# Eight-core early-fusion kernel: masks on GpSimd, value bias through Wo, linear features in halves, gate copy on ScalarE, new engine orders

## The chip, the cores and the metric

One Trainium2 chip, all 8 of its cores. Each core runs the same program on its own inputs, with no exchange between cores. The time is the device time in microseconds of the slowest core; several runs are taken and the median is given. The profile is of one execution, on the slowest of the cores.

## The reference, cut to what matters

Four images of 512 tokens and four texts of 77 tokens; two cores share one pair, and each owns half of the rows of the last stage. What is computed, in order:

```python
# image, per batch element: four attention units of width 64 (queries and keys of width 8)
ecg_out = inter_ecg + alpha * intra_ecg;  pcg_out = inter_pcg + gamma * intra_pcg
seq_img = concat([ecg_out, pcg_out], -1)                       # 512 x 128
# text: embedding rows gathered by token id, plus position rows, then 4 layers:
h = layer_norm(x, ln1);  q, k, v = h @ Wq + bq, h @ Wk + bk, h @ Wv + bv
x = x + (softmax(q k^T / 4 + mask) v) @ Wo + bo
x = x + gelu(layer_norm(x, ln2) @ W1 + b1) @ W2 + b2
# image and text joined (589 rows): causal linear attention, with a residual
f = elu(t) + 1          # feature map of queries and keys;  out = f(q) (f(k)^T v), causal, normalised
# then norm, causal softmax attention with l2-normalised q and k, and
# 8 experts with soft gates: y + sum_e gate_e * (gelu(y @ W1_e + b1_e) @ W2_e + b2_e)
```

The weights of a softmax row add up to one, so a bias of `v` goes through the attention unchanged: `(P (v + bv)) Wo = (P v) Wo + bv Wo`.

## The kernel before, in words

Five engines run hand-written instruction streams that meet in semaphores. Each stream is a list of named steps. `image_steps()` gives the order of the image's steps: `project`, 16 units of `scores`/`turned`/`values` (token attention), `lin_*` (linear attention over four tiles of 128 rows), `f_*` (softmax attention). `text_steps()` gives the four text layers (`t_turn1`, `t_project`, `t_scores`, `t_shift_a/b`, `t_turn_a/b`, `t_values`, `t_out`, `t_turn2`, `t_up`, `t_down`) and then the text's rows of the later stages (`x_*`). `expert_steps()` comes last. `TEXT_AFTER` says, engine by engine, behind how many image steps each text step stands, and `run()` merges the lists; each engine then works in that fixed order, whatever is ready. Image and text are two chains that share the engines until `gate`; from `up(0)` on, only the experts are left.

`KEEP_WARM` puts filler matmuls on TensorE ahead of a step, in units of 256 columns of bf16 zeros, where a spare PSUM place was named (`set_spare`).

The places that matter here:

- SyncE issues all loads in one list (`load`), ScalarE those of the token ids and columns; GpSimd gathers the embedding rows by an indirect DMA, drains, and fills its constant tiles.
- `embed` (VectorE) adds the position rows to the gathered rows. `text_mask` (VectorE) makes `identb` and `tmaskb`, which `t_scores` multiplies in. `prepare` (VectorE) makes `fmaskb`, `fmask_tb`, `spread_w` and clears `gT`; it stands behind the last `values` and ahead of `lin_turn`.
- `t_project` (VectorE) spreads the keys into `tkbd` in two parts and, between them, copies `v` plus its bias into `tv`. `t_out` multiplies the context `tcT` with Wo.
- `lin_turn` normalises four tiles into `xl` and turns them; `lin_keys` multiplies keys and queries for all 512 columns; VectorE takes min(t, 0) into `lmin`, ScalarE the exponential of it, and VectorE `max(t, 0) + exp(min(t, 0))` in `lin_features`, which also spreads the first queries into `lqbd`. GpSimd spreads the other three tiles (`lin_scores`).
- In `t_turn1` and `t_turn2` GpSimd first takes the rate (`tx_rs`, a power of -1/2), and then makes `tx_res`.
- `normalise_again` (VectorE) makes `xf`, the normalised input of the softmax attention.
- `spread` multiplies out the gate of an expert, VectorE copies it from PSUM into `gate_b`, and `gate_out` uses it.

Of the kernel before, what the change touches and what calls it, by code (L numbers as in the profile page):

```python
# [13 lines left out]
F32 = mybir.dt.float32  # L14
# [58 lines left out]
def image_steps():  # L73
# [14 lines left out]
    main += [("values", 2 * n - 1), ("prepare", 0)]  # L88
    main += [("lin_turn", 0), ("lin_keys", 0), ("lin_features", 0)] + [("lin_values", i) for i in range(TT)] + [("lin_turn_keys", 0)]
# [9 lines left out]
    main += [("lin_turn_out", TT - 1), ("f_turn", 0), ("lin_project", TT - 1), ("f_kv", 0), ("f_norm", 0), ("f_squares", 0), ("f_turn", 1),  # L99
# [25 lines left out]
def expert_steps():  # L125

    steps = [("gate", 0), ("y", 0), ("gate_split", 0), ("up", 0), ("up", 1), ("gate_turn", 0)]
    for e in range(E):
# [49 lines left out]
def fusion_kernel(nc, A, out_img, out_txt):  # L178
    ctx = ExitStack()
    with ctx:  # L180
# [33 lines left out]
        warm = sb("warm", [P, 512], BF16)  # L214
        identb = sb("identb", [P, P], BF16)
# [148 lines left out]
        for n in ("""in_tok in_tokv in_const in_masks in_idx in_pos in_pad in_mix in_b1 in_cols in_rows0 in_rows in_txth0 in_txtw0 in_txtw1 in_txtw2 in_txtw3 in_lin in_ffn in_w1 in_w2 warm_ready embedded  # L364
                  zeroed
                  projected qk_high k_spread v_copied qk_ready score max_done row_full row_done st_full exp_done pv_full tok_out
                  tok_stat lin_rate lin_norm lt_full lt_done kq_full lin_min lin_exp lk_done lq_done v_full v_done kt_full kt_done qbd a_full masked qbd_first o_full on_done
# [4 lines left out]
                  t_stat t_rate t_norm t_res t_n1 t_h1 t_kv t_q t_qs t_ks t_vs t_s t_sh t_e t_pt t_pTa t_pTb t_pv t_ctx  t_o t_n2 t_h2 t_f1 t_g t_f2  # L372
# [7 lines left out]
            dve="moments normalised minimum features masked divided f_moments f_normalised scaled_features head_queries key_lengths query_lengths keys_normalised f_maximum probs".split(),  # L380
# [18 lines left out]
        def _(sp):  # L399
# [11 lines left out]
            load("in_mix", mix[:, :], A["mix"].partition_broadcast(P))  # L411
            load("in_txtw0", txt_w[:, 0, 4 * D:NTW], A["txt_w"][0][:, 4 * D:NTW])
# [20 lines left out]
        def _(pool):  # L433
# [3 lines left out]
            pool.memset(nothing[:, :], 0.0)  # L437
            pool.memset(v_tok[:, :, :, CH:CH + 1], 1.0)
# [1329 lines left out]
```

## Time and profile before

| | us |
|---|---|
| median of 3 runs | 186.68 (185.66 to 186.71) |
| the profiled execution, its own time | 185.64 |
| its span on the slowest core (core 0) | 183.7 |
| spans of the eight cores | 178.5 to 183.7 |
| TensorE busy | 167.2 (91%), 28.0 of it fillers |
| VectorE, ScalarE, GpSimd busy | 104.6, 72.0, 25.6 |

The span goes from the first to the last instruction of a core; the time of an execution is 1.9 us more than its span here. In the rows below, a timeline row gives start, duration, engine, line, operation, output tile and inputs; what stands in brackets at its end is how long the engine had been idle and who released it. L541 is the helper of all matmuls and L538 of all transposes, so a matmul is known by its tiles. `PEld` is the load of the weights of a matmul. A row `xN` merges N instructions that follow each other.

### The profile page before, as it was taken

Reading aid. Unit: us, or ns where it says so; the run is one execution under the profiler, and the core shown is the slowest. Engines: PE = TensorE matmul, PEld = TensorE weight load, DVE = VectorE, ACT = ScalarE, POOL = GpSimd, SP = SyncE. Lnnn points to the kernel's source line nnn. Section 1 sums busy time; section 2 is a strip of 40 time slices with the busy share of each in tenths; the row PEclk is TensorE's granted clock in tenths of the full one; section 3 lists DMA queues with packets and bytes.
Section 4 is the critical chain, followed back from the end, with each engine's and each line's share of the span. In section 5 each row is a group of like instructions: output and inputs, shape, how many; then the busy total and the mean of one; then the engine's idle time right before and its main releaser. Section 6 shows DMA issues by size and latency. Waiting matters only on the chain.

```text
span 183.7 us, 3067 instructions; the slowest of 8 cores (178.5 to 183.7 us)
## 1 busy us (share of the span) xinstructions
PE 167.2 (91%) x1143; PEld 122.8 (67%) x1143; DVE 104.6 (57%) x284; ACT 72.0 (39%) x147; POOL 25.6 (14%) x56
## 2 busy tenths in 40 slices
PE   7776999999999799699899989999999999999981
PEld 5454688887987345287767677676567677777751
DVE  3278955578405987624776667776854314333342
ACT  2341145734374036280221080224355654555500
POOL 6014002100202102400103211422220000000000
PEclk9999699999999999966999999999999999999997
DMA  4739999970000000000000000000000000000001
GB/s 70 175 87 268 338 337 280 320 280 4 4 2 0 0 4 0 0 0 2 4 0 2 0 4 0 0 2 0 4 0 0 4 0 0 0 4 0 0 0 33
DMA packets 5226, 10.21 MB, mean 56 GB/s; under 512 B 1155, under 2 KB 1988, under 8 KB 5212
## 3 DMA queue, kind: packets, MB, share of 16 engines
q1 hardware_dynamic: 4948, 9.94, 18.0%
q8 instruction: 9, 0.15, 0.3%
q10 hardware_dynamic: 232, 0.04, 0.2%
q0 software_dynamic: 32, 0.04, 0.1%
q14 instruction: 5, 0.04, 0.1%
HBM read 9.87 MB, written 0.15 MB: 55 GB/s over the span
## 4 chain that ended last, share of the span: by engine, by line
PE 66%; DVE 14%; issue 8%; ACT 5%; POOL 3%; DVEq 2%; POOLq 1%
PE ps L541 60%; PE ps L538 6%; ACT L1043 2%; DVE tx_n L1330 1%; POOL tx_rs L461 1%; DVE lqbd L1349 1%; POOLq L448 1%; DVE la L1358 1%; DVE fnm L1435 1%; DVE lo L1371 1%; DVEq L1273 1%; DVE tkbd L1521 0%; DVE tx_st L1236 0%; DVE tx L1564 0%; DVE fp L1446 0%
## 5 line engine op out<-in xcount | busy, mean ns | idle before, releaser
L541 PE MATMUL ps<-warm 128*128 128x252 bf16 (+2 forms) x137 | 28.0, 312 | 1.3 <-POOL warm L434 1.3
L1139 ACT ACTIVATE hid<-ps,cols 128x296 f32<-128x296 f32 x32 | 15.8, 506 | 13.2 <-PE ps L541 13.2
L541 PEld LDWEIGHTS ps<-warm 128*128 128x128 bf16 x137 | 14.0, 108 | 7.0 <-issue 2.5
L541 PE MATMUL ps<-y_all,w 128*128 128x296 f32 x64 | 17.2, 414 | 0.0
L541 PE MATMUL ps<-hid,w 128*128 128x296 f32 x64 | 17.1, 412 | 0.0
L541 PE MATMUL ps<-v_tok,probT 128*128 128x65 f32 x128 | 16.2, 270 | 0.2
L541 PEld LDWEIGHTS ps<-v_tok,probT 128*128 128x128 f32 x128 | 15.6, 192 | 1.1 <-issue 0.6
L541 PEld LDWEIGHTS ps<-y_all,w 128*128 128x128 f32 x64 | 12.0, 190 | 4.0 <-DVE y_all L1455 0.4
L1066 ACT ACTIVATE probT<-ps 128x512 f32<-128x512 f32 x16 | 9.3, 590 | 12.6 <-PE ps L541 12.6
L541 PEld LDWEIGHTS ps<-hid,w 128*128 128x128 f32 x64 | 11.7, 190 | 3.3
L1298 DVE TENSOR_REDUCE nmax<-ps 128x1 f32<-128x512 f32 x16 | 10.6, 680 | 3.0 <-PE ps L541 2.9
L1043 ACT ACT_TABLE_LOAD x9 | 11.5, 1283 | 0.2
L461 POOL TENSOR_TENSOR tx_rs<-tx_ve,neghalf 77x1 f32<-77x1 f32 x9 | 4.9, 546 | 47.9 <-DVE tx_ve L1240 47.8
L541 PEld LDWEIGHTS ps<-lv,la 128*128 128x128 f32 x64 | 9.8, 227 | 0.3
L541 PE MATMUL ps<-lv,la 128*128 128x65 f32 x64 | 9.6, 305 | 0.0
L1564 DVE TENSOR_TENSOR tx<-ps,tx_res 77x128 f32<-77x128 f32 x8 | 2.3, 288 | 12.5 <-PE ps L541 12.5
L1492 DVE SCALAR_TENSOR_TENSOR gated<-ps,cols,gate_b 128x296 f32<-128x296 f32 x7 | 3.7, 525 | 10.1 <-PE ps L541 10.1
L541 PE MATMUL ps<-kbd,qT 128*128 128x512 f32 x16 | 7.2, 467 | 1.9 <-DVE nmax L1298 1.9
L541 PEld LDWEIGHTS ps<-thT,txt_w 128*128 128x128 f32 x48 | 6.9, 207 | 3.0 <-ACT thT L1168 1.7
L541 PE MATMUL ps<-thT,txt_w 128*128 128x77 f32 x48 | 8.2, 298 | 0.6 <-ACT thT L1144 0.5
L1485 DVE COPY gate_b<-ps 128x296 f32<-128x296 f32 x8 | 3.6, 465 | 7.7 <-PE ps L541 7.7
L541 PE MATMUL ps<-q2T,kbd 128*128 128x256 f32 x32 | 7.8, 325 | 0.0
(286 smaller groups left out, 308.2 us busy)
## 6 DMA issues: line engine op xcount, KB each, us to landing
w<-in_w SPq DMA_DIRECT2D x16, 256.0 KB, 9.4
txt_w<-in_txt_w SPq DMA_DIRECT2D x3, 768.0 KB, 13.6
lin_w<-in_lin_w SPq DMA_DIRECT2D x1, 640.0 KB, 13.0
txt_w<-in_txt_w SPq DMA_DIRECT2D x1, 512.0 KB, 13.6
rows<-in_rows SPq DMA_DIRECT2D x1, 423.5 KB
ffn_w<-in_ffn_w SPq DMA_DIRECT2D x1, 260.0 KB, 11.6
tok_w<-in_tok_w SPq DMA_DIRECT2D x2, 128.0 KB, 3.6
xT<-in_xT SPq DMA_DIRECT2D x1, 256.0 KB, 4.8
```

The source lines that it names most:

```text
L448: pool.drain()
L461: return pool.tensor_tensor(dst, src, neghalf[0:rows_, 0:n], ALU.pow)
L538: return pe.transpose(dst, src, cst[0:rows_in, CONST["ident"]:CONST["ident"] + rows_in])
L541: return pe.matmul(dst, lhsT, rhs, start=start, stop=stop, skip_group_check=True)
L1043: act.activation(unused[:, k:k + 1], nothing[:, :], function)
L1066: act.activation(probT[:, u % 3, :, :, :], ps[:, 2 + u % 2, :].rearrange("p (k t l) -> p k t l", k=2, t=2), ACT.Exp, scale=DQ ** -0.5).the ...
L1139: act.activation(hid[:, e % 2, f, :], ps[:, (0, 1, TA, TB)[f], 0:NALL], ACT.Gelu_apprx_tanh, bias=col("eb", e * EK + f)).then_inc(S["gelu" ...
L1273: dve.drain()
L1298: dve.tensor_reduce(nmax[:, i, c:c + 1], ps[:, u % 2, :], AX.X, ALU.max, negate=True).then_inc(S["max_done"], 1)
L1485: dve.tensor_copy(gate_b[:, e % 2, :], ps[:, 4 + e % 2, 0:NALL]).then_inc(S["gs_done"], 1)
L1492: dve.scalar_tensor_tensor(dst, ps[:, 2 + e % 2, 0:NALL], col("b2", e), gate_b[:, e % 2, :], ALU.add, ALU.mult).then_inc(S["acc_used"], 1)
L1564: dve.tensor_tensor(tx[:, :], ps[0:TXT, bank, 0:D], tx_res[:, :], ALU.add)
```

## The change

- Loads: SyncE waits until the gather has landed (`embedded`) before it issues the loads from `in_txtw0` on. The table of row biases loses `bv`, which goes into `cols`.
- `text_mask` and `prepare` move from VectorE to GpSimd; `prepare` now stands behind `values(8)`. New waits on `prepared` stand ahead of the users on TensorE and VectorE.
- Value bias: `t_out` starts its sum with `bv` (broadcast to 77 columns) times Wo, into bank `TB`; `t_project` multiplies q and v into bank `TA`, and ScalarE copies `v` into `tv` in one instruction.
- Linear features: a product of `identb` with ones adds 1 to the keys and queries in PSUM; ScalarE takes the exponential of (t + 1) - 1 directly from PSUM and VectorE takes `max(t + 1, min(exp, 1))`. `lin_turn`, `lin_keys` and `lin_features` work in two halves of 256 columns; the first half is turned before `values(14)`. GpSimd spreads all four tiles of queries. The text's `x_project` is changed in the same way, in one piece.
- `xf` is made on GpSimd, behind the rate; `tx_res` ahead of the rate.
- The copy of the gate into `gate_b` moves from VectorE to ScalarE, behind `up` in its order.
- `TEXT_AFTER` and `KEEP_WARM` are new for all four engines. The units of filler are 148 before and after, in other places.

```diff
@@ SyncE @@
+            sp.wait_ge(S["embedded"], 16)
             load("in_txtw0", txt_w[:, 0, 4 * D:NTW], A["txt_w"][0][:, 4 * D:NTW])
...
@@ GpSimd @@
+            def prepare(_):
+                pool.wait_ge(S["in_masks"], 16)
+                pool.tensor_copy(fmaskb[:, :], const("fmask", P))
+                pool.tensor_copy(fmask_tb[:, :], const("fmask_t", TXT))
+                pool.tensor_tensor(spread_sel[:, :], cst[:, 0:E], cst[:, E:2 * E], ALU.add)
+                pool.memset(gT[:, :].bitcast(F32), 0.0)
+                pool.drain()
+                pool.memset(y_all[:, NROWS:NALL], 0.0)
+                pool.tensor_copy(spread_w[:, :, :], spread_sel[:, :].unsqueeze(2).broadcast_to([P, E, P])).then_inc(S["prepared"], 1)
...
             def lin_project(i):
                 pool.wait_ge(S["resid"], i + 1)
-                power(rs_f[:, i:i + 1], ve_f[:, i:i + 1], 1).then_inc(S["f_rate"], 1)
+                power(rs_f[:, i:i + 1], ve_f[:, i:i + 1], 1)
+                pool.drain()
+                pool.tensor_scalar(xf[:, i, :], seq[:, i, :], mv_f[:, i, 0:1], rs_f[:, i:i + 1], ALU.subtract, ALU.mult).then_inc(S["f_norm"], 1)
...
@@ TensorE @@
+            def lin_keys(h):
+                part = slice(2 * h * P, 2 * (h + 1) * P)
...
+                for k, n in enumerate(("k", "q")):
...
+                    product(ps[:, 1 + k, part], identb[:, :], onesb[:, :], stop=False)
...
+                    product(ps[:, 1 + k, part], lin_w[:, LW[n]:LW[n] + D], sT[:, part], start=False).then_inc(S["kq_full"], 1)
...
             def t_out(l):
+                product(ps[0:TXT, TB, 0:D], col("bv", l).broadcast_to([P, TXT]), txt_weight(l, "o"), stop=False)
                 pe.wait_ge(S["t_ctx"], l + 1)
-                product(ps[0:TXT, TA, 0:D], tcT[:, :], txt_weight(l, "o")).then_inc(S["t_o"], 1)
+                product(ps[0:TXT, TB, 0:D], tcT[:, :], txt_weight(l, "o"), start=False).then_inc(S["t_o"], 1)
...
@@ ScalarE @@
+            def lin_keys(h):
...
+                    act.activation(lmin[:, k, part], ps[:, 1 + k, part], ACT.Exp, bias=minus_one[:, :]).then_inc(S["lin_exp"], 1)
...
+            def spread(e):
+                act.wait_ge(S["gs_full"], e + 1)
+                if e >= 2:
+                    act.wait_ge(S["acc_used"], e - 1)
+                copy(gate_b[:, e % 2, :], ps[:, 4 + e % 2, 0:NALL]).then_inc(S["gs_done"], 1)
...
@@ VectorE @@
+            def lin_features(h):
...
+                    dve.scalar_tensor_tensor(feat[:, part], lmin[:, k, part], 1.0, ps[:, 1 + k, part], ALU.min, ALU.max).then_inc(S[done], 1)
```

The new orders of TensorE around the linear attention and the end of the softmax attention, step by step (filler units in brackets):

```
values(15), lin_keys(0) [2], t_turn1(2), lin_values(0), t_project(2), lin_values(1), t_scores(2), lin_turn(1), lin_keys(1), t_turn_a(2),
lin_values(2), t_turn_b(2), t_values(2), lin_values(3), t_out(2), lin_turn_keys, t_turn2(2) [13], t_up(2), lin_scores(0), t_down(2) [2], lin_out(0),
t_turn1(3) [2], lin_state(0) [2], lin_scores(1), t_project(3), lin_turn_out(0), t_scores(3), lin_out(1), ...
lin_turn_out(3) [3], x_turn, x_project, x_values, f_turn(0), x_scores [2], lin_project(3), f_kv(0), x_out, f_turn(1), ...
f_scores(0), f_scores(1), x_f_kv [1], x_f_lengths [17], f_turn_probs(0), f_scores(2), x_f_turn_keys [5], x_f_scores [4], ...
```

Before they were:

```
values(15), t_turn1(2), t_project(2), t_scores(2) [13], lin_turn, lin_keys, t_turn_a(2), lin_values(0), (1), (2), t_turn_b(2), t_values(2),
lin_values(3), lin_turn_keys, t_out(2), lin_scores(0) [3], t_turn2(2), t_up(2), lin_out(0), t_down(2), lin_state(0), lin_scores(1), lin_turn_out(0),
t_turn1(3), t_project(3), lin_out(1), ...
lin_turn_out(3) [4], x_turn, x_project [3], x_values, f_turn(0), lin_project(3), x_scores [3], f_kv(0), f_turn(1), x_out, ...
f_scores(0) [3], f_scores(1), x_f_turn, x_f_kv [4], f_turn_probs(0) [5], x_f_lengths [1], f_scores(2), x_f_turn_keys [6], x_f_scores [3], ...
```

On ScalarE the copy of `lin_turn_keys` now stands behind `t_turn2(2)` and its table load, and the squares of `x_f_lengths` stand behind the second exponential of `f_scores`.

## Rows read from the trace of the kernel before

**Rows 1.** The page: span, granted clock in 40 slices, two groups of part 5.

```profile
span 183.7 us, 3067 instructions; the slowest of 8 cores (178.5 to 183.7 us)
...
PEclk9999699999999999966999999999999999999997
...
L1043 ACT ACT_TABLE_LOAD x9 | 11.5, 1283 | 0.2
...
L1485 DVE COPY gate_b<-ps 128x296 f32<-128x296 f32 x8 | 3.6, 465 | 7.7 <-PE ps L541 7.7
```

**Rows 2.** Spans and mean granted clock of two cores.

```profile
core 0: 183.7 us, clock 0.967
...
core 4: 178.5 us, clock 0.999
```

**Rows 3.** Stretches of core 0: length, busy PE, PEld, DVE, ACT, POOL, clock, DMA.

```profile
23.19:58.56 35.37, 35.13 (x325) 30.24 (x322) 18.84 (x52) 18.82 (x35) 4.55 (x9) 1.00 0.48 156
58.56:89.82 31.26, 26.67 (x154) 16.84 (x153) 21.00 (x53) 10.95 (x21) 4.66 (x7) 0.89 0.00 1
```

**Rows 4.** The same of core 4, from the last values on.

```profile
56.27:84.67 28.40, 23.39 (x152) 13.84 (x153) 20.91 (x53) 10.82 (x21) 4.67 (x7) 1.00 0.00 1
84.67:108.40 23.73, 22.44 (x193) 17.25 (x192) 15.98 (x49) 6.45 (x12) 4.21 (x7) 1.00 0.01 2
108.40:137.55 29.15, 27.95 (x227) 19.06 (x228) 19.70 (x67) 12.12 (x34) 6.64 (x9) 1.00 0.00 1
```

**Rows 5.** Fillers alone, two of these stretches of core 4.

```profile
56.27:84.67 28.40, 3.25 (x14) 1.46 (x14) 0.00 (x0) 1.00 0.00 1
...
108.40:137.55 29.15, 7.03 (x40) 3.89 (x41) 0.00 (x0) 1.00 0.00 1
```

**Rows 6.** The experts on core 0, the same columns as Rows 3.

```profile
149.20:178.20 29.00, 29.00 (x121) 22.03 (x119) 10.57 (x22) 12.26 (x25) 0.00 (x0) 1.00 0.00 1
```

**Rows 7.** Timeline of the start on core 0.

```profile
3.14 1.19 POOL L442 DMA_INDIRECT tx<-in_item_emb,tok_idx  x1 [1.20 <-DMA tok_idx<-in_tok_idx]
...
13.15 0.29 DVE L1263 TENSOR_TENSOR tx<-tx,pos 77x128 f32<-77x128 f32 x1 [0.81 <-DMA tx<-in_item_emb,tok_idx]
...
16.37 0.21 DVE L1271 CAST identb<-cst 128x128 bf16<-128x128 f32 x1
...
16.92 1.28 DVE L1298 TENSOR_REDUCE nmax<-ps 128x1 f32<-128x512 f32 x2
```

**Rows 8.** Timeline of the start on core 1.

```profile
12.48 0.29 DVE L1263 TENSOR_TENSOR tx<-tx,pos 77x128 f32<-77x128 f32 x1
```

**Rows 9.** Timeline of core 0 from the last values on.

```profile
57.56 1.00 PE L541 MATMUL ps<-v_tok,probT 128*128 128x65 f32 x8
...
61.53 0.71 POOL L461 TENSOR_TENSOR rs<-ve,neghalf 128x2 f32<-128x2 f32 x1 [3.11 <-DVE ve L1326]
...
64.00 1.11 DVE L1330 TENSOR_SCALAR xl<-seq,mv,rs 128x128 f32<-128x128 f32 x4
...
67.34 0.69 DVE L1341 TENSOR_SCALAR lmin<-ps 128x512 f32<-128x512 f32 x1 [0.36 <-PE ps L541]
...
70.35 1.04 POOL L478 TENSOR_TENSOR lqbd<-lq,cols 128x512 f32<-128x512 f32 x1 [8.11 <-DVE lq L1346]
70.37 1.57 DVE L1349 TENSOR_TENSOR lqbd<-lq,cols 128x512 f32<-128x512 f32 x1
...
76.64 1.46 DVE L1330 TENSOR_SCALAR tx_n<-tx,tx_mv,tx_rs 77x128 f32<-77x128 f32 x1 [0.65 <-POOL tx_rs L461]
...
78.16 0.28 PE L538 MATMUL ps<-cst,tx_n 77*128 77x77 f32 x1 [1.64 <-DVE tx_n L1330]
```

**Rows 10.** The same 16 matmuls (lin_out(0)) on core 0 and on core 4.

```profile
80.51 3.60 PE L541 MATMUL ps<-lv,la 128*128 128x65 f32 x16
...
77.63 1.94 PE L541 MATMUL ps<-lv,la 128*128 128x65 f32 x16
```

**Rows 11.** Timeline of core 0: the second exponential of f_scores.

```profile
132.96 0.67 ACT L1114 ACTIVATE fp<-ps,fnb,rq 128x384 f32<-128x384 f32 x1
```

More of the change, by code:

```diff
@@ L87, in image_steps @@
             main.append(("max_rows", 1))
-    main += [("values", 2 * n - 1), ("prepare", 0)]
-    main += [("lin_turn", 0), ("lin_keys", 0), ("lin_features", 0)] + [("lin_values", i) for i in range(TT)] + [("lin_turn_keys", 0)]
+    main.append(("values", 2 * n - 1))
+    main.insert(main.index(("values", n)) + 1, ("prepare", 0))
+    main.insert(main.index(("values", 2 * n - 2)), ("lin_turn", 0))
+    main += [("lin_keys", 0), ("lin_values", 0), ("lin_features", 0), ("lin_values", 1), ("lin_turn", 1), ("lin_keys", 1), ("lin_features", 1),
+             ("lin_values", 2), ("lin_values", 3), ("lin_turn_keys", 0)]
     main.append(("lin_scores", 0))
@@ L148 @@
-    ('x_project_out', 0): 5, ('f_turn_keys', 1): 6, ('f_scores', 0): 3, ('x_f_kv', 0): 4, ('f_turn_probs', 0): 5, ('x_f_lengths', 0): 1, ('x_f_turn_keys', 0): 6, ('x_f_scores', 0): 3, ('f_turn_probs', 2): 8,
-    ('f_values', 3): 1, ('gate', 0): 2, ('up', 0): 6
+    ('scores', 2): 11, ('scores', 3): 1, ('scores', 4): 12, ('t_turn1', 0): 2, ('t_project', 0): 1,
+    ('t_turn_a', 0): 5, ('t_turn_b', 0): 8, ('values', 0): 1, ('turned', 2): 4, ('t_turn2', 0): 1,
+    ('t_values', 1): 1, ('values', 8): 5, ('t_down', 1): 6, ('lin_keys', 0): 2, ('t_turn2', 2): 13, ('t_down', 2): 2, ('t_turn1', 3): 2, ('lin_state', 0): 2, ('t_turn_a', 3): 3, ('lin_scores', 2): 1, ('lin_turn_out', 3): 3, ('x_scores', 0): 2, ('x_project_out', 0): 9, ('f_lengths', 0): 6, ('f_turn_keys', 1): 3,
@@ L529, in x_f_rates @@
                 power(xrq[0:FH * OWNT, :], xrq[0:FH * OWNT, :], 1, FH * OWNT).then_inc(S["x_pool"], 1)
-            run("pool", dict(values=values, lin_scores=lin_scores, lin_project=lin_project, f_squares=f_squares, f_query_rates=f_query_rates, t_turn1=t_turn1, t_turn2=t_turn2,
+            run("pool", dict(prepare=prepare, text_mask=text_mask, values=values, lin_scores=lin_scores, lin_project=lin_project, f_squares=f_squares, f_query_rates=f_query_rates, t_turn1=t_turn1, t_turn2=t_turn2,
                      x_norm=x_norm, x_scores=x_scores, x_f_norm=x_f_norm, x_f_lengths=x_f_lengths, x_f_rates=x_f_rates))
@@ L645, in lin_turn_keys @@
+                pe.wait_ge(S["v_done"], 2)
+                pe.wait_ge(S["lq_done"], 2)
                 set_spare(1, 0, 512)
@@ L1667, in x_f_turn_probs @@
                 dve.tensor_scalar(xfp[0:n, :], xfp[0:n, :], xsum[0:n, :], None, ALU.mult).then_inc(S["x_dve"], 1)
[L1669 to L1671 removed]
+            run("vector", dict(y=y, project=project, embed=embed, scores=scores, max_rows=max_rows, values=values, lin_turn=lin_turn, lin_features=lin_features, lin_scores=lin_scores, lin_out=lin_out,
+                     lin_state=lin_state, lin_project=lin_project, f_turn=f_turn, f_query=f_query, f_squares=f_squares, f_rates=f_rates, f_query_rates=f_query_rates, f_scores=f_scores,
+                     f_turn_probs=f_turn_probs, f_collect=f_collect, gate=gate, gate_split=gate_split, gate_turn=gate_turn, gate_out=gate_out, finish=finish,
                      t_turn1=t_turn1, t_project=t_project, t_shift_a=t_shift_a, t_shift_b=t_shift_b, t_turn_b=t_turn_b, t_values=t_values, t_out=t_out,
[L1673 removed]
+                     t_turn2=t_turn2, t_down=t_down, x_norm=x_norm, x_turn=x_turn, x_features=x_features, x_scores=x_scores, x_out=x_out, x_project_out=x_project_out, x_f_norm=x_f_norm, x_f_turn=x_f_turn,
                      x_f_kv=x_f_kv, x_f_lengths=x_f_lengths, x_f_rates=x_f_rates, x_f_scores=x_f_scores, x_f_turn_probs=x_f_turn_probs))
```

212 lines of the change are left out of this document (92 added, 120 removed).

## The prediction, made before the changed kernel was run

> **What bounds the kernel now.** I read the page first, then the spans of the cores, then the stretches by engine, and last the timeline of the stretches where TensorE stands. The experts come last and are TensorE from end to end: 29.00 of 29.00 us [rows 6]. Nothing in them can get shorter by this change, so its worth is what it takes from the time before `up(0)`. There the image and the text share one TensorE in a written order. While the token values run, TensorE has work all the time, 35.13 of 35.37 us [rows 3]. The slack lies behind: between the last `values` and the end of `t_project(3)` TensorE is busy for 23.39 of 28.40 us on core 4, and 3.25 of these are fillers [rows 4, 5]. So 8.3 us of that stretch are waits or fillers. The next stretch has 1.3 us of idle time (23.73 - 22.44), the one up to `gate` 1.2 us of idle time (29.15 - 27.95) and 7.0 us of fillers [rows 4, 5].
>
> The second thing is the clock. The page shows the granted clock at 6 tenths in two places [rows 1]. In the second, `lin_out(0)` takes 3.60 us on core 0 and 1.94 us on core 4, where the clock was not cut [rows 10]: that is the level of 1.2 GHz against 2.4. Ahead of it stands the longest wait of TensorE in this stretch, 1.64 us for `tx_n` [rows 9]. The same stretch is 31.26 us long on core 0 and 28.40 us on core 4 [rows 3, 4], so the cut costs 2.9 us. It is most of why core 0 takes 183.7 us and core 4 178.5 us [rows 2]. The slowest core sets the time, and the sum is made for core 0.
>
> The profiled execution took 185.64 us for a span of 183.7 us, 1.9 us outside of it [rows 1]. Its time is 1.0 us below the median of the runs, 186.68 us, which lies within the runs' own spread. I make the sum against 185.64.
>
> **The change part by part.**
>
> *Start.* On core 0 the gather is issued at 3.14 us and VectorE waits 0.81 us for it, up to 13.15 us [rows 7]. On core 1 the same addition starts at 12.48 us without a wait [rows 8]. With the big loads held back until the gather is in, core 0 should not wait either: 0.8 us, on core 0 alone. If the gather's time is its own and not that of the loads beside it, this is nil. Loads issued some microseconds later are hidden: `in_txtw0` is wanted by `t_up(0)`, and the last weights only by `up(0)`. `text_mask` leaves VectorE ahead of the next score maximum, from 16.37 to 16.92 us [rows 7]: 0.55 us, and VectorE is what the scores wait for here. On GpSimd it stands behind the rate of layer 0 and ahead of nothing urgent; its user `t_scores(0)` comes two scores later. Term: -1.3 us, from -0.5 to -1.4.
>
> *Token values.* The fillers between `turned(0)` and the last `values` go from 24 units to 18. A unit is 256 columns, 0.107 us at 2.4 GHz, so -0.6 us. The two transposes of `lin_turn(0)` and the two first products of bv with Wo move in, each of the latter as long as the product they stand before: some 0.6 us. TensorE has no idle time here that could hide them [rows 3]. `prepare` on GpSimd stands behind `t_turn2(1)`, some five units of values ahead of its first user. Its longest part, 1024 columns of `spread_w`, is twice the 512 columns for which GpSimd took 1.04 us [rows 9]; whether VectorE's two `xl` and its `tx_n` are held meanwhile is a rival below. Term: 0, from -0.7 to +0.7.
>
> *Linear features*, from the last `values` (57.56 us plus 1.00) on [rows 9]. Four waits go:
> - The rate `rs` is there at 62.24 us (61.53 + 0.71), `xl` starts at 64.00 us, because `prepare` stands before it: 1.76 us.
> - The minimum, 0.69 us for one of two passes, on the way from product to exponential.
> - The first `lqbd` takes 1.57 us on VectorE and ends 0.55 us behind the one of GpSimd that ran beside it (70.35 + 1.04): 1.0 us of it was a hold. On GpSimd, from the first half, it is done long before it is wanted.
> - `tx_n` took 1.46 us, where four `xl` of the same kind and larger take 1.11 us together; GpSimd made its next `lqbd` meanwhile. TensorE waited 1.64 us for it. GpSimd makes that `lqbd` ahead of the rate now: 1.46 less some 0.4 is 1.0 us.
>
> Together 4.5 us of the 8.3. What is next late is ScalarE: the copy of the turned keys now stands behind `t_turn2(2)` and its table load of 1.28 us [rows 1], and `lin_scores(0)` waits for that copy. The products with ones are four of 256 columns of bf16, 0.43 us, and bv with Wo some 0.2 us more. That is +1.9 us against -4.5: term -2.6 us. If the table load hides behind `t_up(2)` and the 13 fillers stand in what was a wait, it is -3.9. If the halves bring new waits (the second `lin_features` stands behind `t_turn_b(2)`, which waits for an exponential that stands behind both of `lin_keys(1)`), one of these handoffs, the 1.0 us hold again, is paid and the rest of the saving halves: -0.8.
>
> *Clock.* With the 1.64 us wait cut to one below 1 us, the clock should stay up as on core 4: -2.9 us. This is no certainty: core 4 kept it with the same wait, so it is near its edge, and the new order leaves a wait ahead of `lin_scores(0)`, behind `t_up(2)`. Ends 0 and -2.9; I take -2.9.
>
> *Linear tiles.* `xf` on GpSimd is 128 columns, a quarter of 1.04 us or more against VectorE's quarter of the 1.11 us for four; it saves a handoff and costs about that. The copy of `v` on ScalarE makes room for the second half of `tkbd`. Term 0: idle time is 1.3 us in all here [rows 4].
>
> *Softmax attention up to the gate.* `lin_project(3)` now stands behind `x_scores`, which waits for GpSimd; the squares of `x_f_lengths` behind a second exponential, 0.67 us [rows 11]; fillers from `x_scores` to `gate` go from 50 units, `x_project` included, to 59, +1.0 us. With both it is +1.7; if the fillers stand in waits that were there anyway, 0. The squares are on the text's chain, which ends here last, so I take +1.3.
>
> *Experts.* Eight copies of 0.465 us [rows 1] on ScalarE, busy for 12.26 of 29.0 us [rows 6], make 16.0: hidden under TensorE's products; without that cover one copy per expert, 3.7 us. Term 0.
>
> Sum: -1.3 + 0 - 2.6 - 2.9 + 0 + 1.3 + 0 = -5.5. 185.64 - 5.5 = 180.1 us.
>
> **The rivals.**
>
> *The clock falls all the same, once*, ahead of `lin_scores(0)` or in another new wait: 180.1 + 2.9 = 183.0 us. For it: the page shows it falling twice on this core now [rows 1], and it takes one slow core out of eight. Against it: the wait gets shorter and 13 fillers stand before it.
>
> *GpSimd holds VectorE.* Two rows show a VectorE instruction that ends only when GpSimd's does [rows 9]. Now `prepare`, `text_mask`, four `xf` and the first `lqbd` are on GpSimd too. Price 1.0 us for each meeting on the path; the likely ones are `xl` of the second half with `lqbd`, `tx_n` with `prepare`, and one `xf`: 180.1 + 3.1 = 183.2 us. The Trainium skill, page "Trainium Architecture — The Big Picture", section "What this means for kernel authors", has it that VectorE and GpSimd contend for a shared port pair, and that this is an exclusive lock and not a split of the bandwidth. By that rule the rows are no accident and every such meeting costs a whole GpSimd instruction; by it `tx_n` may stand through all of `prepare`. That the rows agree (1.57 us and 1.46 us) is why this rival gets a chance of its own.
>
> *The orders eat the gain.* The linear term is -0.8, the last term +1.7, the start -0.5, and the clock is lost once: 185.64 + 0.4 = 186.0 us, no change.
>
> *The change ends slower:* the clock falls in three places on one core, each 2.9 us: 180.1 + 8.7 = 188.8 us. Places: the thinned values, where single fillers are gone; the wait ahead of `lin_scores(0)`; the wait of `x_f_lengths`, for which 17 fillers stand. From the third fall on it is over 188.5 us, slower. For it: core 0 shows two low places now [rows 1]. Against it: fillers stand in two of the three.
>
> *The gather isn't sooner:* 180.1 + 0.8 = 180.9 us, within the forecast's own range.
>
> **How the numbers follow.** About 1% is what a measurement of this kernel can tell from no change: faster is below 184.8, slower above 188.5. Forecast (178 to 182, the gather's rival within it) 0.42. One fall 0.27. GpSimd's holds 0.13, a third of it with a fall besides (186.1). Orders 0.10. Slower 0.08. Faster: 0.42 + 0.27 + 0.09 = 0.78; same: 0.04 + 0.10 = 0.14; slower 0.08. The range ends below where the linear term is -3.9, the values -0.7 and the last term +0.2, 177.0. It ends above with the orders' case, 186.0. What it leaves out is the case of three falls, part of the holds with a fall, and little below.
>
> **What would show it.** In the profile after: `tx` on core 0 without a wait; `xl` of the second half right behind `rs`; no minimum, the exponentials reading PSUM; `lin_scores(0)` only behind `t_up(2)`, and `t_down(2)` ahead of `lin_out(0)`; a granted clock of 1.00 through `lin_out(0)`, 16 matmuls in 1.9 us; the stretch to the end of `t_project(3)` at some 26 us; the one from `lin_turn_out(3)` to `gate` at some 30. The prediction is wrong if the clock row shows 6 in a new place, if `tx_n` or `xl` takes over 1 us beside GpSimd, or if the experts' stretch isn't 29 us.

## The result, and the profile after

The changed kernel takes 181.51 us (median of 4 runs, 181.22 to 182.76) against 186.17 us for the kernel before on the same chip: ratio 0.975, 95% interval 0.971 to 0.979, faster. The forecast was 180.1 us with a range from 177.0 to 186.0. Beside the later runs, on other chips, the kernel before took 184.9 to 185.7 us; single kernels are compared below by their ratio to it and by stretches of their profiled execution.

The head of the page after: the span of the slowest core, the busy shares, and the granted clock in 40 slices.

```profile
span 179.4 us, 3124 instructions; the slowest of 8 cores (177.3 to 179.4 us)
...
PE 164.8 (92%) x1161; PEld 122.8 (68%) x1161; DVE 94.0 (52%) x253; ACT 75.5 (42%) x162; POOL 33.4 (19%) x72
...
PEclk9999999999999999999999999999999999999998
```

The two low places of [rows 1] are gone on this core. It is another core, though: the spans and mean granted clocks show that the slowest is core 4, and that core 0, for which the sum was made, fell from 183.7 us [rows 2] to 177.3.

```profile
core 0: 177.3 us, clock 0.998
core 1: 178.2 us, clock 0.999
core 2: 178.3 us, clock 0.982
core 3: 177.5 us, clock 0.994
core 4: 179.4 us, clock 0.995
```

The stretches of core 0 after, cut at the same instructions in both kernels: `turned(0)`, the end of the last `values`, the start of v's product in `t_project(3)`, `lin_turn_out(3)`, `gate`; the last is the experts' of [rows 6]. Columns: window, length, then busy time and instructions by engine, granted clock, DMA.

```profile
22.22:55.94 33.72, 33.39 (x286) 29.39 (x286) 18.31 (x51) 18.74 (x35) 6.71 (x15) 1.00 0.50 160
55.94:80.24 24.30, 21.94 (x149) 13.42 (x149) 14.23 (x40) 10.96 (x23) 5.82 (x8) 1.00 0.00 1
80.24:105.22 24.98, 23.25 (x204) 18.49 (x205) 17.09 (x47) 7.15 (x14) 5.76 (x9) 1.00 0.01 2
105.22:136.20 30.98, 28.27 (x235) 20.48 (x237) 19.12 (x63) 11.69 (x34) 8.18 (x11) 1.00 0.01 1
...
142.71:171.71 29.00, 29.00 (x121) 22.05 (x119) 6.94 (x14) 14.75 (x33) 0.00 (x0) 1.00 0.00 1
```

Core 0 of the kernel before, cut at the same places (the second cut lies 0.56 us ahead of the one in [rows 3]):

```profile
58.56:89.26 30.70, 26.11 (x149) 16.29 (x148) 20.87 (x52) 10.79 (x21) 4.66 (x7) 0.89 0.00 1
89.26:113.60 24.34, 23.10 (x200) 17.82 (x199) 16.16 (x50) 6.59 (x13) 4.20 (x7) 1.00 0.01 2
113.60:142.68 29.08, 28.27 (x228) 19.04 (x228) 19.65 (x67) 12.09 (x34) 6.64 (x9) 1.00 0.00 1
```

On core 0 the linear features took 6.4 us less, the linear tiles 0.64 more, the softmax attention 1.90 more, the experts the same 29.00, and the way to the end of the values 2.6 less (58.56 to 55.94, of which 0.9 is that its first load came earlier). Together 6.4 us.

Now the linear features by instruction, core 0 after (start, duration, engine, line, operation, and in brackets the idle time before it with its releaser):

```profile
58.91 0.70 POOL L468 TENSOR_TENSOR rs<-ve,neghalf 128x2 f32<-128x2 f32 x1 [3.46 <-DVE ve L1357]
...
60.29 1.32 DVE L1361 TENSOR_SCALAR xl<-seq,mv,rs 128x128 f32<-128x128 f32 x2
60.45 2.08 POOL L483 TENSOR_TENSOR lqbd<-lq,cols 128x512 f32<-128x512 f32 x2 [0.84 <-DVE lq L1372]
...
70.08 0.34 DVE L1361 TENSOR_SCALAR tx_n<-tx,tx_mv,tx_rs 77x128 f32<-77x128 f32 x1 [0.66 <-POOL tx_rs L468]
...
71.24 1.28 ACT L1085 ACT_TABLE_LOAD   x1
...
72.64 0.57 ACT L1078 ACTIVATE lktok<-ps 128x512 f32<-128x512 f32 x1
...
73.31 1.13 PE L568 MATMUL ps<-lqbd,lk 64*128 64x512 f32 x4 [0.92 <-issue]
...
75.83 2.00 PE L568 MATMUL ps<-lv,la 128*128 128x65 f32 x16 [0.19 <-DVE la L1380]
```

`tx_n` takes 0.34 us, where it was held for 1.46 [rows 9]. `lin_out(0)` takes 2.00 us, the upper level of the clock [rows 10]. Two things are new: the two `xl` of the second half take 1.32 us beside GpSimd's `lqbd`, and `lin_scores(0)` stands for 0.92 us until `lktok` is copied behind a table load.

### The profile page after: what moved, and what is told of

Same layout as the page of the kernel before. It is cut to its first block, busy times and chain, and to the rows that moved or that the text cites. A ratio compares the mean times of both kernels' runs of the same rounds, so it can differ in the third digit from the quotient of the medians.

```text
span 179.4 us, 3124 instructions; the slowest of 8 cores (177.3 to 179.4 us)
## 1 busy us (share of the span) xinstructions
PE 164.8 (92%) x1161; PEld 122.8 (68%) x1161; DVE 94.0 (52%) x253; ACT 75.5 (42%) x162; POOL 33.4 (19%) x72
## 4 chain that ended last, share of the span: by engine, by line
PE 63%; issue 16%; DVE 9%; POOL 4%; DMA 3%; ACT 2%; DVEq 1%; POOLq 1%; SPq 0%
PE ps L568 58%; PE ps L565 5%; DMA xT<-in_xT 3%; POOL tx_rs L468 1%; POOLq L489 1%; DVE tkbd L1530 1%; POOL xf L490 1%; DVE xl L1361 1%; DVE nmax L1329 1%; POOL lqbd L483 1%; DVE fp L1457 0%; ACT fp L1157 0%; POOL xfr L468 0%; DVE tx_n L1361 0%; DVE tok_o L1347 0%
## 5 line engine op out<-in xcount | busy, mean ns | idle before, releaser
L568 PE MATMUL ps<-warm 128*128 128x252 bf16 (+2 forms) x138 | 25.7, 313 | 1.3 <-POOL warm L439 1.3
L568 PE MATMUL ps<-y_all,w 128*128 128x296 f32 x64 | 17.2, 414 | 0.2 <-DVE y_all L1466 0.2
L568 PEld LDWEIGHTS ps<-thT,txt_w 128*128 128x128 f32 x48 | 6.0, 191 | 3.9 <-ACT thT L1193 1.7
L568 PEld LDWEIGHTS ps<-lv,la 128*128 128x128 f32 x64 | 8.2, 191 | 0.8 <-DVE la L1380 0.4
L568 PE MATMUL ps<-lv,la 128*128 128x65 f32 x64 | 8.0, 271 | 0.2 <-DVE la L1380 0.2
L568 PE MATMUL ps<-thT,txt_w 128*128 128x77 f32 x48 | 7.0, 283 | 0.4 <-ACT thT L1193 0.4
L1380 DVE TENSOR_TENSOR la<-ps,cst 128x1024 f32<-128x1024 f32 x4 | 4.9, 1218 | 4.3 <-PE ps L568 4.1
L568 PE MATMUL ps<-kbd,qT 128*128 128x512 f32 x16 | 6.7, 439 | 0.1
L1221 ACT ACTIVATE thT<-ps,cols 128x77 f32<-128x77 f32 x4 | 1.7, 416 | 11.1 <-PE ps L565 11.0
```

Source lines behind the costliest of these rows:

```text
L568: return pe.matmul(dst, lhsT, rhs, start=start, stop=stop, skip_group_check=True)
L1380: dve.tensor_tensor(la[:, i % 2, :, :], ps[:, 0:2, :].rearrange("p g (h t) -> p (g h) t", h=LH // 2), const("c01", P).unsqueeze(1).broadca ...
```

## The experiments

All stretches are from profiled executions, one for each kernel; the times are medians of 4 runs or more. "A fall" is a granted clock below 9 tenths between the last `values` and `t_project(3)`. It was there on 7 of 8 cores of the kernel before, and on 1 of 8 (core 2) of the changed one.

**1. The fillers ahead of `t_turn2(2)`, out of the changed kernel.**

```
+KEEP_WARM.update({('t_turn2', 2): 0})
```

> The changed kernel without the 13 fillers ahead of the transpose of tx_n in layer 2 (t_turn2(2)). Clock theory (mine): TensorE then stands some 1.8 us for tx_n, as it stood 1.64 us in the kernel before, and the clock falls behind it on some cores: lin_out(0) 3.6 us instead of 2.0 there, the stretch from the last values to t_project(3) 27 us instead of 24.3 on them, the time 183 to 184.4 us instead of 181.5. Rival, the clock does not hang on these fillers: no core falls more than in the changed kernel, 181.5 us within 0.5.

Measured: 181.75 us, ratio 0.982 (0.973 to 0.992). Five of 8 cores fall (1, 2, 4, 5, 6). On core 6, the slowest at 179.8 us, the stretch takes 26.3 us, 2.0 more than without a fall. TensorE of that core:

```profile
71.05 0.29 PE L570 MATMUL ps<-cst,tx_n 77*128 77x77 f32 x1 [1.80 <-DVE tx_n L1366]
...
73.88 2.08 PE L573 MATMUL ps<-lqbd,lk 64*128 64x512 f32 x4 [0.15 <-issue]
...
78.00 2.29 PE L573 MATMUL ps<-lv,la 128*128 128x65 f32 x16
```

`lin_scores(0)` takes 2.08 us behind the wait of 1.80; without a fall it takes 1.13. So the clock does hang on the fillers: 5 of 8 cores fall without them, and 12 of 56 over the seven kernels that keep them (the changed one and runs 4, 5, 6, 7, 9 and 10). On core 6 the clock falls behind the wait of 1.80; on the other four cores only behind the next one, 0.92 us ahead of `lin_scores(0)`, which the fillers leave in place. The theory's sizes were missed: the clock is up again earlier than it said, `lin_out(0)` takes 1.90 to 2.29 us on the cores that fall, and the stretch 25.8 to 26.3 us, not 27. The ratio is 0.982 where the whole change has 0.975, with intervals that overlap, so the times don't tell the two kernels apart. The changed kernel's slowest core is slow for another reason, below.

**2. The same fillers, put into the kernel before.**

```
+KEEP_WARM.update({('t_turn2', 2): 13})
```

> The kernel before with 13 fillers ahead of t_turn2(2), in the wait of 1.64 us, and nothing else. Clock theory: lin_out(0) takes 1.9 to 2.0 us on every core, the stretch from the last values to t_project(3) 27.8 us on every core, as on core 4 before, and the time falls from 186.2 to some 183.3 us: over half of the change's gain is then a matter of fillers. Rival, the fall comes from the other waits of the stretch: the clock falls as before and the time stays at 186.2 within 0.6.

Measured: 182.44 us, ratio 0.988 (0.979 to 0.996). No core falls in this stretch. It takes 27.85 us on core 0 instead of 30.70, and `lin_out(0)` 1.94 instead of 3.60 [rows 10]:

```profile
57.67:85.52 27.85, 24.35 (x156) 13.89 (x156) 20.78 (x52) 10.69 (x21) 4.67 (x7) 1.00 0.00 1
```

```profile
75.58 1.58 PE L546 MATMUL ps<-warm 128*128 128x512 bf16 x7
...
79.03 1.94 PE L546 MATMUL ps<-lv,la 128*128 128x65 f32 x16
```

One line gives a ratio of 0.988 where the whole change gives 0.975: about half of it, though the interval of 0.979 to 0.996 leaves room for much more or less. The slowest core (7, at 180.3 us) is slow at the start: it waits for the gather, as in run 10, and its clock falls there.

**3. The linear order: `lktok` ahead of the table load, `lin_scores(0)` in the wait for `tx_n`.**

```
+MOVE = {"scalar": ((('lin_turn_keys', 0), ('t_turn2', 2)),),
+        "tensor": ((('lin_scores', 0), ('t_turn2', 2)), (('lin_state', 0), ('t_down', 2)))}
+KEEP_WARM.update({('lin_scores', 0): 5, ('t_turn2', 2): 0})
```

(each pair: a step, and the step it is put ahead of)

> The changed kernel with ScalarE's copy of the turned keys ahead of t_turn2(2) and its table load, lin_scores(0) on TensorE in the wait for tx_n (5 fillers ahead of it instead of 13 behind it), and lin_state(0) ahead of t_down(2). Theory that the copy behind the table load is what ended last there: TensorE's wait of 0.92 us ahead of lin_scores(0) goes and the stretch from the last values to t_project(3) is 22.5 to 23 us instead of 24.3, the time 180.0 us. Rival, the text's chain (tx_n, thT, gelu and its table load) ends last anyway: 24.0 us or more, the time 181.3 or more.

Measured: 177.88 us, ratio 0.964 (0.956 to 0.973); no core falls, the cores lie between 175.0 and 175.9 us. The stretch takes 22.28 us, 2.0 less. On core 0, TensorE and ScalarE:

```profile
68.51 0.49 PE L587 MATMUL ps<-warm 128*128 128x512 bf16 x2
69.19 1.13 PE L587 MATMUL ps<-lqbd,lk 64*128 64x512 f32 x4 [0.19 <-issue]
70.25 0.29 PE L584 MATMUL ps<-cst,tx_n 77*128 77x77 f32 x1
```

```profile
68.49 0.60 ACT L1097 ACTIVATE lktok<-ps 128x512 f32<-128x512 f32 x1 [0.29 <-PE ps L584]
...
71.01 1.28 ACT L1104 ACT_TABLE_LOAD   x1
```

The product fills the wait for `tx_n` as well as fillers did, and the wait of 0.92 us is gone. By the ratios (0.975 to 0.964) the time falls by 2.0 us, which is what the stretch gives; without that wait no core falls either. Three things were moved at once, and what each of them gives was not tried.

**4. GpSimd's first `lqbd` held until `xl` is made.**

```
             def lin_scores(i):                     # GpSimd
+                if i == 0:
+                    pool.wait_ge(S["lin_norm"], TT)
                 pool.wait_ge(S["lq_done"], i // 2 + 1)
```

> The changed kernel with the first lqbd of GpSimd held until both xl of the second half are made, so that they no longer run side by side. Hold theory: the two xl take 0.6 us together instead of 1.32, TensorE's wait of 0.39 us for them goes, the stretch from the last values to t_project(3) shrinks by 0.2 to 0.4 us; the time by as much, 181.2 us. Rival, xl is slow for another reason: still 1.3 us and 181.5 us.

Measured: 179.88 us, ratio 0.972 (0.964 to 0.980), too near to 0.975 to tell by the time. VectorE and then GpSimd on core 0:

```profile
60.23 0.59 DVE L1363 TENSOR_SCALAR xl<-seq,mv,rs 128x128 f32<-128x128 f32 x2
```

```profile
60.91 2.04 POOL L485 TENSOR_TENSOR lqbd<-lq,cols 128x512 f32<-128x512 f32 x2 [1.35 <-DVE xl L1363]
```

0.59 us instead of 1.32, with the same `lqbd` on GpSimd; the stretch takes 23.69 us, 0.6 less. The hold is real and cost 0.6 us, more than the 0.2 to 0.4 that was expected. In the changed kernel one of the two `xl` took 0.34 us and the other 1.07 (shortest, median and longest in ns):

```profile
L1361 DVE TENSOR_SCALAR xl<-seq,mv,rs x2: 338/702/1065, 60.3 to 60.5; 128x128 f32<-128x128 f32 x2
```

The Trainium skill, page "SBUF — State Buffer", section "SBUF: two separate sides", states that when a GpSimd instruction and a VectorE one that needs the port pair they share meet, the one that starts first holds the pair for its whole length and the other waits. In the changed kernel the second `xl` ends at 61.61 us and the first of the two `lqbd` at some 61.5 (60.45 and half of 2.08), which agrees.

**5. `xf` back on VectorE.**

```
-                pool.tensor_scalar(xf[:, i, :], seq[:, i, :], mv_f[:, i, 0:1], rs_f[:, i:i + 1], ...)
+                normalise(xf[:, i, :], seq[:, i, :], mv_f[:, i, 0:1], rs_f[:, i:i + 1])   # VectorE
```

> The changed kernel with the normalising of xf back on VectorE, in the places of the kernel before (rate on GpSimd, xf on VectorE). My forecast took the move of xf as free. If it is free, the stretches from t_project(3) to lin_turn_out(3) (24.98 us) and from there to gate (30.98 us) stay as they are within 0.1. Rival, from the changed kernel's trace: xf takes 0.80 us on GpSimd against 0.34 on VectorE, and the GpSimd work queued behind it starts that much later: the first stretch 24.4 us, as before (24.34), the second 30.5 us, the time 180.4 us.

Measured: 180.04 us, ratio 0.972 (0.967 to 0.977). Linear tiles, `lin_turn_out(3)` to `f_scores(0)`, `f_scores(0)` to `gate`, core 5 (4 other cores fall in this execution):

```profile
80.21:104.97 24.76, 23.26 (x207) 18.49 (x206) 17.30 (x48) 7.15 (x14) 4.22 (x7) 1.00 0.01 2
104.97:120.91 15.94, 14.34 (x100) 10.53 (x99) 11.65 (x38) 5.11 (x12) 5.34 (x7) 1.00 0.00 1
120.91:135.57 14.66, 13.73 (x139) 9.87 (x139) 8.01 (x29) 6.55 (x22) 1.22 (x2) 1.00 0.01 2
```

Against 24.98, 15.97 and 15.01 on core 0 of the changed kernel. `xf` is worth 0.22 us in the tiles and nothing up to `f_scores(0)`; neither theory's sizes hold. The 0.35 us of the last stretch are told under what the runs showed of the hardware.

**6. The squares ahead of the second exponential.**

```
+MOVE = {"scalar": ((('x_f_lengths', 0), ('f_scores', 1)),)}
+KEEP_WARM.update({('x_f_lengths', 0): 9})
```

> The changed kernel with ScalarE's squares of x_f_lengths ahead of the second exponential again, and 9 fillers ahead of x_f_lengths instead of 17. Theory that the text's chain ends last before the gate: f_scores(0) to x_f_lengths 3.9 us instead of 4.65, and the gain of 0.7 us is kept up to gate (f_scores(0) to gate 14.3 us instead of 15.0), the time 180.8. Rival, the image's chain of exponentials ends last and is now later by the 0.4 us of the squares: f_scores(0) to gate 15.0 us or more, the time 181.5 or more.

Measured: 180.63 us, ratio 0.975 (0.970 to 0.980). `f_scores(0)` to `x_f_lengths`, and from there to `gate`, core 0:

```profile
121.45:125.45 4.00, 3.61 (x20) 2.23 (x20) 2.35 (x9) 1.62 (x7) 0.00 (x0) 1.00 0.00 0
125.45:136.47 11.02, 9.54 (x111) 6.94 (x111) 5.66 (x21) 5.06 (x16) 1.21 (x2) 1.00 0.01 2
```

The lengths come 0.65 us earlier and `gate` doesn't: 15.02 us in all, as 15.01 before the edit. The rival's outcome is right but not its reason: the next wait is for the text's keys, whose squares VectorE makes only behind the scaling of the first probabilities:

```profile
128.16 0.29 PE L579 MATMUL ps<-cst,xkv 77*128 77x77 f32 x1 [0.55 <-DVE xkv L1663]
```

**7. `lin_project(3)` first, and 13 fillers out.**

```
+MOVE = {"tensor": ((('lin_project', 3), ('x_scores', 0)),)}
+KEEP_WARM.update({('x_scores', 0): 0, ('x_project_out', 0): 4, ('f_lengths', 0): 0})
```

(The expectation speaks of 11 of 25 fillers; the edit took out 13 of 22.)

> The changed kernel with lin_project(3) ahead of x_scores on TensorE again, and 11 of its 25 fillers up to f_scores(0) taken out (x_scores 0 instead of 2, x_project_out 4 instead of 9, f_lengths 0 instead of 6; f_turn_keys stays 3). Theory that lin_project(3) stood behind GpSimd's wait: lin_turn_out(3) to f_scores(0) 15.0 to 15.2 us instead of 15.96, the time 180.7 us. Rival, the fillers stand in waits and the text ends last: 15.9 us and no change.

Measured: 180.70 us, ratio 0.976 (0.971 to 0.981); 15.79 us to `f_scores(0)`, 0.2 less. Little of it, then. What stands there is seen in the changed kernel's core 0, TensorE:

```profile
113.09 0.51 PE L565 MATMUL ps<-cst,xf 128*128 128x128 f32 x2
114.24 1.13 PE L568 MATMUL ps<-ffn_w,fT 128*128 128x256 f32 x4 [0.64 <-DVE fT L1412]
```

The new order has `f_turn(1)` behind `x_out`, so the copy `fT` lies open; before, `x_out` hid it.

**8. `prepare` back on VectorE**, in front of the first `lin_features`, with its six instructions and the drain among them as they were.

> The changed kernel with the masks and the spread matrix (prepare) made by VectorE again, ahead of the first lin_features, where the kernel before made them. My forecast: they stood on the path with 1.76 us, so the stretch from the last values to t_project(3) is 25.5 to 26.1 us instead of 24.30 and the time 182.7 to 183.3 us (and more where TensorE's longer wait lets the clock fall). Rival, the path has other waits of that length beside it and GpSimd holds VectorE as much: 24.3 to 24.8 us, no change of the time beyond 0.5.

Measured: 182.87 us, ratio 0.987 (0.982 to 0.992). The stretch takes 25.75 us on core 0, 1.45 more, and three cores fall in it (3, 4 and 7; core 4, the slowest at 182.1 us, twice).

```profile
56.20:81.95 25.75, 22.14 (x151) 13.43 (x150) 15.55 (x46) 10.94 (x23) 5.80 (x8) 1.00 0.00 1
```

So most of the 1.76 us that the prediction took for `prepare` was on the path.

**9. Three orders of the softmax attention's start as before.**

```
+MOVE = {"tensor": ((('lin_project', 3), ('x_scores', 0)), (('f_turn', 1), ('x_out', 0))),
+        "vector": ((('lin_project', 3), ('x_scores', 0)),)}
+KEEP_WARM.update({...})        # as in 7
```

> The changed kernel with three orders of the softmax attention's start as they were: on TensorE lin_project(3) ahead of x_scores and f_turn(1) ahead of x_out, on VectorE lin_project(3) ahead of x_scores; and the same 11 fillers out as in the run with lin_project(3) first, which alone gave 0.2 us. New theory from that run's trace: f_turn(1) behind x_out leaves TensorE standing 0.64 us for the copy fT, and all that follows is late by it; lin_turn_out(3) to f_scores(0) is 15.0 to 15.3 us instead of 15.96, the time 180.6 us. Rival: f_turn(1) now waits for xf of GpSimd ahead of x_out and loses as much there; 15.7 us or more.

Measured: 179.88 us, ratio 0.971 (0.966 to 0.977). To `f_scores(0)` 15.40 us instead of 15.97, between the two theories: 0.4 us come from `f_turn(1)` and `lin_project(3)` on VectorE, but TensorE now stands 1.01 us for GpSimd's `xf`:

```profile
111.76 0.33 PE L585 MATMUL ps<-cst,xf 128*128 128x128 f32 x1 [1.01 <-POOL xf L510]
```

On core 5 the clock falls in a new place, ahead of `x_f_lengths`: 6.32 us from `f_scores(0)` instead of 4.64.

**10. The big loads without the wait on the gather.**

```
-            sp.wait_ge(S["embedded"], 16)
             load("in_txtw0", ...)
```

> The changed kernel with SyncE's wait on the token gather taken out, so that the big loads are issued without it as in the kernel before. My forecast: the loads beside the gather delay it on some core; tx waits for it by up to 0.8 us there and starts at 12.5 to 13.2 us instead of 11.8 to 12.0, and that core's turned(0) is later by as much; the time 181.5 to 182.3 us. Rival: the gather's time is its own, or its wait is hidden by the score maxima on VectorE; turned(0) and the time stay as they are within 0.3 us.

Measured: 182.72 us (11 runs), ratio 0.983 (0.979 to 0.987). Core 1 and core 4 wait for the gather again, and are the slowest (180.1 and 180.6 us). VectorE of core 1 and of core 4, and then core 1's granted clock in 40 slices:

```profile
13.23 0.29 DVE L1302 TENSOR_TENSOR tx<-tx,pos 77x128 f32<-77x128 f32 x1 [2.40 <-DMA tx<-in_item_emb,tok_idx]
...
13.42 0.29 DVE L1302 TENSOR_TENSOR tx<-tx,pos 77x128 f32<-77x128 f32 x1 [0.94 <-DMA tx<-in_item_emb,tok_idx]
```

```profile
PEclk9999699999999999999999999999999999999997
```

On both cores the clock falls behind this wait, as on core 0 before [rows 1]: `turned(0)` starts 20.5 us after the projections on core 1, 17.2 on core 0 of the changed kernel. It doesn't always: in the three kernels without SyncE's wait (before, runs 2 and 10) 8 of 24 cores stand for the gather by 0.74 us or more, and the clock falls there on 4 of the 8 and on none of the others. In the eleven kernels with it, 2 of 88 cores stand for the gather, by 0.46 us at most. With SyncE's wait, `tx` of core 0 stands directly behind a score maximum:

```profile
10.51 1.29 DVE L1329 TENSOR_REDUCE nmax<-ps 128x1 f32<-128x512 f32 x2
11.83 0.29 DVE L1303 TENSOR_TENSOR tx<-tx,pos 77x128 f32<-77x128 f32 x1
```

**11. All of it:** 3, 4, 5 and 9 together, `x_f_lengths` ahead of `f_scores(1)` on ScalarE and of `f_turn_probs(0)` on VectorE, with 9 fillers and 3 in `x_f_turn_keys`.

> The changed kernel with all of these: the linear order of the earlier run (worth 2.0 us in its stretch), lqbd behind xl (0.6), xf on VectorE (0.2 to 0.4), the f orders with 11 fillers out, and x_f_lengths ahead on both ScalarE (ahead of the second exponential) and VectorE (key lengths ahead of the first scaling of probabilities), with 9 fillers ahead of it instead of 17. If they add up: last values to t_project(3) 21.7 to 22.3 us, lin_turn_out(3) to gate 29 to 29.6 us instead of 30.98, the time 176 to 176.8 us. Rival: the text's chain stays where it was in the last stretch (its keys end last, not its lengths), 30.3 us there and 177.3 us.

Measured: 176.01 us (175.62 to 176.81), ratio 0.952 (0.946 to 0.957). The gains add up: 21.67 us for the linear features, 24.76 for the tiles, 29.43 up to `gate`.

```profile
55.60:77.27 21.67, 20.78 (x147) 13.03 (x145) 13.50 (x40) 11.06 (x23) 5.77 (x8) 1.00 0.00 1
77.27:102.03 24.76, 23.27 (x206) 18.49 (x206) 17.30 (x48) 7.15 (x14) 4.23 (x7) 1.00 0.01 2
102.03:131.46 29.43, 26.33 (x221) 18.59 (x220) 19.51 (x66) 11.78 (x34) 6.83 (x9) 1.00 0.00 1
```

One core (1, 174.4 us; the others 172.2 to 173.1) falls ahead of `x_f_lengths`, where fillers were taken out, and sets the time: on it `f_scores(0)` to `x_f_lengths` is 5.67 us, on core 0 3.98.

**12. All of it, with 22 fillers ahead of the projections** (`keep_warm(22, start=True)` for 18).

> The kernel of the run with everything, with 22 fillers ahead of the first projection instead of 18. Theory: on a core where the first load comes late (first projection at 5.8 us or later) TensorE stands over half a microsecond there and runs the four projections at the low level, 3.8 us instead of 2.0, which makes it the slowest core; with 22 fillers no core does, turned(0) by 22.9 us on every core, and the time falls by 0 to 1 us against the run without. Rival: four more fillers at the low level only delay the projections on every core, by 0.3 to 0.9 us, and the time rises by that.

Measured: 176.19 us (176.08 to 176.28), ratio 0.952 (0.948 to 0.957), the same as 11. No core runs all four projections at the low level (1.88 to 2.47 us), though four start them at 5.90 us or later (`turned(0)` by 23.18 us, one 0.3 later than expected). In run 11 no core did either, with its latest start at 5.62 us, so the time had nothing to gain here. Core 0 sets the time, with the fall ahead of `x_f_lengths`.

## Why the prediction was right or wrong

**Clock (-2.9): right in mechanism, on core 0 exact (30.70 to 27.85 in run 2).** Runs 1 and 2 show it both ways round. But it is the fillers alone that cut the wait: without them TensorE still stands 1.80 us for `tx_n` (run 1), though `tx_n` itself takes 0.34 us and not 1.46. "Once all the same" happened too, on core 2: behind the new wait ahead of `lin_scores(0)` that the prediction named. Its price there is 1.6 us (25.9 us for the stretch instead of 24.3), not 2.9. The other changed kernels that kept this wait and the 13 fillers (runs 4, 5, 6, 7, 9, 10) show falls here on 1 to 4 cores, run 3, without the wait, on none.

**Linear features (-2.6, ends -0.8 and -3.9): mis-sized.** It measured -3.55 (27.85 to 24.30). `prepare` cost 1.45 of the 1.76. The table load's cost is read as the 0.92 us wait that is left of 1.28, with the rest hidden behind `t_up(2)`; run 3, which takes the wait away, moves other things too. Which of the other three removals gave more than it was charged was not tried. The rival of GpSimd's holds came true once, `xl` with `lqbd`, for 0.6 us and not three times for 1.0. The `tx_n` of this stretch was not held; the one that met `prepare` (layer 1, at 46.94 us, inside the token values) took 0.54 us instead of 0.34.

**Softmax attention (+1.3, ends 0 and +1.7): +1.90, outside its bounds, and for another reason.** "The squares are on the text's chain, which ends here last" failed: run 6 moved them and `gate` stayed, because the keys end later. `lin_project(3)` behind `x_scores`, and most of the fillers, cost 0.2 (run 7). What the prediction did not list is `f_turn(1)` behind `x_out`; with the orders put back and `xf` on VectorE (run 11) the 15.97 us become 15.00. The last 0.35 us against the kernel before (14.65) stay open. From `f_scores(0)` to `gate` it lost 0.58: 0.35 is a stand of VectorE, told in the last section, and the rest came back in run 11, with the lengths ahead on both engines.

**Linear tiles (0): +0.64.** `xf` "costs about that" was wrong: it takes 0.80 us on GpSimd, not a quarter of 1.04, against 0.34 on VectorE. That explains 0.22 (run 5); 0.42 stay open.

**Start and values (-1.3 and 0): near on core 0, in part by luck, and not for the kernel.** The two are read together, because the new order has products of layer 0 (`t_turn_b`, `t_values`) ahead of `turned(0)` that stood behind it. From the projections to the last `values` core 0 took 52.6 us before and 50.9 after, 1.7 less; core 3 went from 51.2 to 50.5, and cores 4 and 5 got slower (50.8 to 52.3, 50.7 to 51.5). Core 0 also got rid of a fall of the clock here (the first low place of [rows 1]), to which the sum gave no term. And the gather was not late "on core 0 alone": in the same trace VectorE of core 2 stands 1.04 us for it. Run 10 shows that SyncE's wait keeps the gather early; what a late gather costs is more than 0.8 us where the clock falls behind it.

**"The slowest core sets the time, and the sum is made for core 0": the step that failed.** After the change core 4 is the slowest in the profiled execution, and its first products do it, which no term of the sum holds. Its TensorE, at the start:

```profile
1.30 3.96 PE L568 MATMUL ps<-warm 128*128 128x252 bf16 x18 [1.30 <-POOL warm L439]
5.80 3.78 PE L568 MATMUL ps<-xT,tok_w 128*128 128x512 f32 x4 [0.54 <-DMA xT<-in_xT]
```

Its first load came late, TensorE stood 0.54 us, and the four projections took 3.78 us, where core 2 took 1.88. The late load is not enough by itself: core 3 of the same execution started at 5.70 us and took 1.98, and core 0 of the kernel before stood 1.20 us, started at 5.98 and took 1.98. On core 4 the clock had not risen by then, as its 18 fillers ran at 0.22 us each up to the last. Why it strikes one core and not the next the runs don't show; in run 12, with four more fillers, four late starters took 1.90 to 2.47. Its `turned(0)` starts at 24.38 us, core 3's at 22.48, and it takes 179.4 us where it took 178.5 before [rows 2]. The same start is seen on one core in runs 6 and 7 (`turned(0)` at 24.5 us). Core 0's own -6.4 goes beyond the sum's -5.5; 0.9 of it is its earlier first load, and in the rest the misses cancel (-0.4 at the start and -0.95 in the linear features against +0.64 and +0.6), which is luck. The kernel's -4.4 (185.64 to 181.22 in the profiled runs) doesn't reach it.

**Experts (0): right**, 29.00 us, ScalarE busy for 14.75 of them with copies of 0.41 us. The gate copy was not tried by itself, nor the halves, the minimum, or bv through Wo.

**The signs of being wrong.** Two that the prediction set itself came true: the clock row of core 2 has a 6 in a new place, at `lin_scores(0)`, and one `xl` took 1.07 us beside GpSimd. The experts' stretch held at 29.00 us.

## What to carry to other kernels

Ask of every wait of the tensor engine what it does to the clock before asking what it costs itself: one line of fillers was about half of this change. Then sum for every core, not for the one that is slowest now: a disturbance that strikes one core in eight will be on some core in most executions, and the gain ends where the next core's disturbance begins. When an order is written anew, list each step that loses its cover, as `fT` did here, and take useful work for a wait ahead of fillers (run 3).

## What the runs showed of the hardware

- The low level at the start does not show in the granted clock: the page of core 4 has 9 in its first slices, while 18 fillers of 252 columns take 3.96 us, 0.22 us each, and later 0.107 us. There the durations have to be read.
- The falls are a matter of chance by core, at the same instructions: 7, 5, 1 and 0 of 8 cores in the kernel before, in run 1, in the changed kernel and in run 2. They cost from 1.5 us (core 2 of run 1, 25.77 us for the stretch against 24.31) to 3.8 (core 2 before, 31.60 against core 4's 27.84 between the same instructions).
- VectorE stands 0.43 us for nothing that the profile shows, ahead of the same small reduction, in the changed kernel:

```profile
126.23 0.28 DVE L1640 TENSOR_REDUCE xss<-xsq 77x2 f32<-77x128 f32 x1 [0.43 <-issue]
```

  It is gone in runs 5 and 8, which have 4 and 6 more VectorE instructions ahead of it, and `x_f_lengths` to `x_f_scores` takes 2.32 us there instead of 2.67: 0.35 of the 0.58 us that `f_scores(0)` to `gate` lost on core 0 against the kernel before (14.43 to 15.01). All eight kernels with 207 VectorE instructions ahead of it have the stand (the changed one and runs 1, 3, 4, 6, 7, 9 and 10); those with 209, 211, 213 and 230 have 0.08 us there. So it goes with the place of the instruction in VectorE's program; what it is the runs don't show.
